# Reordered engine queues in the two attention groups of a four-layer transformer kernel

## The edit

All ten order tables (five engines, two groups) are replaced by new permutations of the same steps. Instructions, their number, shapes and tiles stay as they are. Because K may now come after V on TensorE or before it, GpSimd's CS step, which overwrites the context that both read, also waits for K of the unit before. The PSUM bank of a shared step is given out by its place in the TensorE list, so it moves along. In the tables K of a unit now mostly stands ahead of V and earlier among the S and T steps of the units before; S and T steps of different units alternate less in places; many RS steps stand later.

The diff, cut to the parts that matter (the first group's TensorE start, the stretches around units 3 and 15 of the second group on TensorE, its start on the DMA queue, and VectorE's list around RS of units 0 and 12):

```diff
 ORDERS = {
     "L0": {
...
-        "pe": """XT0.0 K0.0 V0.0 K1.0 Q0.0 Q1.0 V1.0 XT0.1 ANY0.4 V2.0 ANY0.5 Q0.1 Q1.1 XT0.2 K0.1 V0.1 Q0.2 K1.1 V1.1
-            Q1.2 V2.1 S0.0 S1.0 XT0.3 S2.0 S3.0 S4.0 Q0.3 S5.0 Q1.3 S6.0 S7.0 K0.2 S8.0 S9.0 NM0.0 K1.2 S10.0 S11.0
-            T0.0 T1.0 S12.0 T2.0 S13.0 T3.0 S14.0 T4.0 S15.0 T5.0 S0.1 S1.1 AV0.0 NM1.0 S2.1 AV1.0 S3.1 T6.0 T7.0
...
+        "pe": """XT0.0 K0.0 K1.0 V0.0 V1.0 Q0.0 Q1.0 V2.0 XT0.1 Q0.1 Q1.1 V0.1 XT0.2 V1.1 V2.1 ANY0.4 ANY0.5 K0.1 K1.1
+            Q0.2 Q1.2 XT0.3 S0.0 S1.0 S2.0 S3.0 S4.0 S5.0 S6.0 S7.0 S8.0 K0.2 S9.0 NM0.0 S10.0 Q0.3 Q1.3 S11.0 K1.2
+            T0.0 S12.0 T1.0 S13.0 S14.0 T2.0 T3.0 S15.0 T4.0 T5.0 NM1.0 AV0.0 T6.0 S0.1 S1.1 T7.0 AV1.0 S2.1 S3.1
...
     "L2": {
-        "sp": """CL0.2 CL0.3 WL0.4 KD0.0 QD0.0 KR0.0 QR0.0 QD0.1 KD0.1 QR0.1 KR0.1 QD0.2 WL1.4 CL0.12 KD0.2 QD0.3 CL0.13
...
+        "sp": """CL0.2 CL0.3 KD0.0 WL0.4 CL0.12 QD0.0 KR0.0 QR0.0 KD0.1 QD0.1 CL0.13 WL1.4 KR0.1 QR0.1 QD0.2 KD0.2 QR0.2
...
-            RS1.0 RS2.0 NMS1.1 KL0.3 S1.2 RS3.0 RS4.0 RS5.0 S2.2 KL1.3 S3.2 RS6.0 W0.8 S4.2 RS7.0 S5.2 RS8.0 S6.2
...
+            RS0.0 W0.8 RS1.0 RS2.0 RS3.0 RS4.0 RS5.0 S0.2 S1.2 S2.2 S3.2 S4.2 S5.2 RS6.0 S6.2 S7.2 S8.2 NMD0.2 RS7.0
...
+            S8.15 NMD0.15 S9.15 RS7.12 S10.15 NMS0.15 S11.15 S12.15 S13.15 S14.15 S15.15 RS8.12 NMD1.15 RS9.12 BR0.14
...
-            T0.1 S9.1 V2.2 T1.1 S10.1 T2.1 S11.1 OT0.0 T3.1 S12.1 T4.1 S13.1 S14.1 T5.1 O0.0 S15.1 S0.2 AV0.1 K0.3
-            NM1.1 S1.2 AV1.1 K1.3 T6.1 S2.2 T7.1 S3.2 S4.2 T8.1 S5.2 T9.1 T10.1 S6.2 T11.1 S7.2 S8.2 AV2.1 S9.2 AV3.1
...
-            S15.13 T4.13 O0.12 T5.13 S0.14 S1.14 NM1.13 K0.15 S2.14 AV0.13 T6.13 S3.14 K1.15 T7.13 S4.14 T8.13 S5.14
...
+            AV1.0 T8.0 T9.0 T10.0 T11.0 AV2.0 S0.1 S1.1 AV3.0 S2.1 V0.2 V1.2 V2.2 S3.1 S4.1 BT0.0 S5.1 S6.1 S7.1 S8.1
+            K0.3 K1.3 S9.1 S10.1 NM0.1 OT0.0 S11.1 S12.1 T0.1 T1.1 S13.1 T2.1 S14.1 T3.1 S15.1 T4.1 T5.1 O0.0 NM1.1
...
+            S11.13 V0.14 V1.14 V2.14 S12.13 T0.13 S13.13 T1.13 BT0.12 S14.13 T2.13 T3.13 S15.13 T4.13 K0.15 K1.15
+            XT0.15 NM1.13 T5.13 OT0.12 S0.14 S1.14 S2.14 S3.14 T6.13 Q0.15 Q1.15 T7.13 T8.13 S4.14 S5.14 AV0.13 T9.13
...
                     context_is_there(pool, un)
                     if prev:
+                        pool.wait_ge(*sg.after("k_psum", prev))
                         pool.wait_ge(*sg.after("v_psum", prev))
                     pool.tensor_copy(cH[:, :, 0:SC], context(un)).then_inc(sg["c_hi"], 1)
```

More of the change, by code:

```diff
@@ L479 @@
     "L0": {
[L480 to L484, removed]
-            CS0.9 STAT0.9 CS0.10 STAT0.10 CS0.11 STAT0.11""",
@@ L486 @@
[L486 to L530, removed]
@@ new lines @@
+        "sp": """FL0.1 CL0.2 ML0.4 ML0.5 WL0.4 KD0.0 QD0.0 CL0.3 ML0.6 ML0.7 KR0.0 QR0.0 QD0.1 KD0.1 CL0.8 QR0.1 KR0.1
+            QD0.2 KD0.2 QR0.2 KR0.2 QD0.3 CL0.9 KD0.3 QR0.3 KR0.3 QD0.4 KD0.4 QR0.4 KR0.4 QD0.5 KD0.5 QR0.5 KR0.5
+            ML0.8 WL0.8 QD0.6 KD0.6 QR0.6 ML0.9 KR0.6 QD0.7 KD0.7 QR0.7 CL0.10 KR0.7 KD0.8 ML0.10 KR0.8 QD0.8 CL0.11
+            QR0.8 KD0.9 ML0.11 KR0.9 QD0.9 KD0.10 QR0.9 WX0.8 KR0.10 QD0.10 QR0.10 KD0.11 KR0.11 QD0.11 QR0.11""",
+        "pool": """VC0.0 STAT0.0 STAT0.1 CS0.1 STAT0.2 STAT0.3 STAT0.4 STAT0.5 CS0.2 CS0.3 STAT0.6 STAT0.7 CS0.8 STAT0.8
+            CS0.9 STAT0.9 CS0.10 STAT0.10 CS0.11 STAT0.11""",
@@ new lines @@
+        "act": """W0.0 W1.0 W2.0 W3.0 XT0.0 K0.0 K1.0 V0.0 V1.0 V2.0 XT0.1 V0.1 XT0.2 V1.1 V2.1 K0.1 K1.1 XT0.3 K0.2 NMS0.0
+            K1.2 T0.0 T1.0 T2.0 T3.0 T4.0 T5.0 NMS1.0 T6.0 T7.0 AV0.0 T8.0 T9.0 T10.0 T11.0 AV1.0 NMS0.1 V0.2 V1.2
+            V2.2 T0.1 T1.1 OT0.0 T2.1 T3.1 K0.3 NMS1.1 T4.1 T5.1 K1.3 W0.4 T6.1 T7.1 AV0.1 T8.1 T9.1 T10.1 T11.1
+            AV1.1 NMS0.2 V0.3 V1.3 W1.4 W2.4 T0.2 OT0.1 T1.2 T2.2 T3.2 XT0.4 T4.2 T5.2 V2.3 NMS1.2 K0.4 T6.2 T7.2
+            AV0.2 T8.2 T9.2 T10.2 T11.2 NMS0.3 T0.3 T1.3 AV1.2 V0.4 XT0.5 OT0.2 T2.3 T3.3 NMS1.3 T4.3 T5.3 K0.5 T6.3
+            T7.3 T8.3 T9.3 T10.3 NMS0.4 T11.3 T0.4 T1.4 AV0.3 AV1.3 NMS1.4 V0.5 T2.4 T3.4 OT0.3 AV0.4 AV1.4 XT0.6
+            W3.4 NMS0.5 T0.5 T1.5 V0.6 OT0.4 K0.6 AV0.5 NMS1.5 T2.5 T3.5 AV1.5 XT0.7 OT0.5 V0.7 K0.7 W0.8 W1.8 W2.8
+            NMS0.6 XT0.8 T0.6 T1.6 K0.8 K1.8 AV0.6 NMS1.6 T2.6 T3.6 AV1.6 V0.8 NMS0.7 V1.8 V2.8 T0.7 T1.7 AV0.7 K0.9
+            NMS1.7 K1.9 OT0.6 T2.7 T3.7 XT0.9 AV1.7 V0.9 V1.9 V2.9 K0.10 OT0.7 K1.10 NMS0.8 W3.8 T0.8 T1.8 T2.8 T3.8
+            T4.8 T5.8 AV0.8 NMS1.8 XT0.10 T6.8 T7.8 T8.8 T9.8 T10.8 T11.8 NMS0.9 AV1.8 V0.10 V1.10 V2.10 T0.9 T1.9
+            T2.9 T3.9 T4.9 T5.9 K0.11 NMS1.9 K1.11 T6.9 T7.9 OT0.8 T8.9 T9.9 AV0.9 XT0.11 T10.9 T11.9 AV1.9 V0.11
+            V1.11 NMS0.10 V2.11 T0.10 T1.10 T2.10 T3.10 T4.10 T5.10 OT0.9 AV0.10 NMS1.10 T6.10 T7.10 T8.10 T9.10
+            T10.10 T11.10 AV1.10 NMS0.11 T0.11 T1.11 T2.11 T3.11 T4.11 T5.11 OT0.10 NMS1.11 AV0.11 T6.11 T7.11 T8.11
+            T9.11 T10.11 T11.11 AV1.11 OT0.11""",
@@ new lines @@
+        "dve": """STAT0.0 W0.0 STAT0.1 W1.0 W2.0 W3.0 XL0.0 KL0.0 KL1.0 QS0.0 QH0.0 QL0.0 STAT0.2 XL0.1 QS0.1 STAT0.3 XL0.2
+            MM0.4 MM0.5 ANS0.4 ANS0.5 ANM0.4 ANM0.5 QH0.1 QL0.1 KL0.1 KL1.1 QS0.2 XL0.3 S0.0 S1.0 QH0.2 S2.0 S3.0
+            S4.0 S5.0 S6.0 S7.0 S8.0 NMD0.0 QL0.2 S9.0 KL0.2 NMS0.0 QS0.3 S10.0 S11.0 S12.0 KL1.2 S13.0 S14.0 S15.0
+            NMD1.0 NMS1.0 S0.1 S1.1 QH0.3 S2.1 S3.1 S4.1 S5.1 S6.1 S7.1 QL0.3 NMD0.1 S8.1 S9.1 NMS0.1 S10.1 BR0.0
+            BN0.0 S11.1 S12.1 S13.1 S14.1 S15.1 NMD1.1 OL0.0 NMS1.1 OX0.0 KL0.3 RS0.0 S0.2 RS1.0 S1.2 KL1.3 W0.4
+            RS2.0 S2.2 RS3.0 S3.2 RS4.0 S4.2 RS5.0 S5.2 RS6.0 S6.2 RS7.0 S7.2 RS8.0 NMD0.2 RS9.0 S8.2 NMS0.2 RS10.0
+            S9.2 BR0.1 RS11.0 BN0.1 STAT0.4 S10.2 W1.4 W2.4 S11.2 S12.2 S13.2 OL0.1 S14.2 S15.2 S0.3 NMD1.2 S1.3
+            XL0.4 S2.3 S3.3 S4.3 OX0.1 AMB0.4 RS0.1 QS0.4 NMS1.2 QH0.4 RS1.1 QL0.4 RS2.1 KL0.4 RS3.1 S5.3 RS4.1 S6.3
+            RS5.1 S7.3 RS6.1 NMD0.3 RS7.1 S8.3 NMS0.3 RS8.1 S9.3 RS9.1 S10.3 RS10.1 S11.3 RS11.1 S12.3 STAT0.5 BR0.2
+            S13.3 BN0.2 S14.3 S15.3 XL0.5 NMD1.3 S0.4 QS0.5 OL0.2 QH0.5 NMS1.3 QL0.5 S1.4 KL0.5 NMD0.4 S2.4 NMS0.4
+            OX0.2 S3.4 RS0.2 NMD1.4 RS1.2 AMB0.5 RS2.2 AMB0.6 NMS1.4 RS3.2 RS4.2 RS5.2 BR0.3 RS6.2 BN0.3 RS7.2 MM0.6
+            RS8.2 RS9.2 ANS0.6 RS10.2 ANM0.6 RS11.2 S0.5 STAT0.6 OL0.3 S1.5 BR0.4 NMD0.5 XL0.6 NMS0.5 W3.4 BN0.4 S2.5
+            OX0.3 QS0.6 RS0.3 QH0.6 RS1.3 QL0.6 RS2.3 OL0.4 RS3.3 S3.5 KL0.6 NMD1.5 RS4.3 OX0.4 NMS1.5 RS5.3 AMB0.7
+            RS6.3 RS7.3 RS8.3 MM0.7 RS9.3 RS10.3 ANS0.7 RS11.3 RS0.4 STAT0.7 RS1.4 ANM0.7 RS2.4 RS3.4 BR0.5 RS4.4
+            BN0.5 RS5.4 XL0.7 RS6.4 RS7.4 RS8.4 RS9.4 RS10.4 OL0.5 RS11.4 QS0.7 STAT0.8 QH0.7 QL0.7 OX0.5 S0.6 S1.6
+            KL0.7 NMD0.6 W0.8 NMS0.6 W1.8 W2.8 XL0.8 S2.6 S3.6 KL0.8 NMD1.6 KL1.8 NMS1.6 RS0.5 AMB0.8 MM0.8 RS1.5
+            RS2.5 ANS0.8 RS3.5 S0.7 S1.7 QS0.8 NMD0.7 QH0.8 RS4.5 QL0.8 NMS0.7 RS5.5 S2.7 RS6.5 S3.7 RS7.5 NMD1.7
+            RS8.5 BR0.6 RS9.5 BN0.6 RS10.5 ANM0.8 KL0.9 NMS1.7 RS11.5 KL1.9 STAT0.9 OL0.6 MM0.9 AMB0.9 OX0.6 ANS0.9
+            RS0.6 XL0.9 RS1.6 ANM0.9 RS2.6 RS3.6 RS4.6 RS5.6 RS6.6 RS7.6 QS0.9 S0.8 QH0.9 S1.8 QL0.9 S2.8 S3.8 S4.8
+            S5.8 S6.8 BR0.7 RS8.6 BN0.7 S7.8 KL0.10 NMD0.8 S8.8 KL1.10 OL0.7 NMS0.8 S9.8 S10.8 RS9.6 S11.8 S12.8
+            RS10.6 S13.8 S14.8 S15.8 RS11.6 NMD1.8 STAT0.10 OX0.7 W3.8 NMS1.8 S0.9 S1.9 S2.9 XL0.10 S3.9 S4.9 S5.9
+            MM0.10 S6.9 ANS0.10 S7.9 RS0.7 NMD0.9 RS1.7 AMB0.10 QS0.10 NMS0.9 QH0.10 S8.9 S9.9 QL0.10 RS2.7 ANM0.10
+            S10.9 S11.9 S12.9 S13.9 S14.9 RS3.7 S15.9 RS4.7 NMD1.9 RS5.7 BR0.8 NMS1.9 KL0.11 RS6.7 BN0.8 KL1.11 RS7.7
+            AMB0.11 RS8.7 RS9.7 RS10.7 RS11.7 OL0.8 STAT0.11 S0.10 S1.10 MM0.11 S2.10 XL0.11 ANS0.11 S3.10 S4.10
+            OX0.8 QS0.11 S5.10 QH0.11 S6.10 QL0.11 S7.10 S8.10 NMD0.10 S9.10 NMS0.10 S10.10 S11.10 S12.10 BR0.9
+            S13.10 S14.10 BN0.9 S15.10 RS0.8 NMD1.10 RS1.8 ANM0.11 OL0.9 NMS1.10 RS2.8 RS3.8 OX0.9 S0.11 S1.11 S2.11
+            S3.11 S4.11 S5.11 S6.11 S7.11 S8.11 NMD0.11 RS4.8 S9.11 NMS0.11 S10.11 S11.11 S12.11 S13.11 BR0.10 S14.11
+            BN0.10 S15.11 RS5.8 NMD1.11 RS6.8 RS7.8 NMS1.11 OL0.10 RS8.8 RS9.8 RS10.8 RS11.8 RS0.9 RS1.9 OX0.10 RS2.9
+            RS3.9 RS4.9 RS5.9 RS6.9 RS7.9 RS8.9 RS9.9 RS10.9 RS11.9 RS0.10 RS1.10 RS2.10 RS3.10 RS4.10 RS5.10 RS6.10
+            RS7.10 RS8.10 RS9.10 RS10.10 RS11.10 BR0.11 BN0.11 OL0.11 OX0.11 RS0.11 RS1.11 RS2.11 RS3.11 RS4.11
+            RS5.11 RS6.11 RS7.11 RS8.11 RS9.11 RS10.11 RS11.11""",
@@ new lines @@
+        "pe": """XT0.0 K0.0 K1.0 V0.0 V1.0 Q0.0 Q1.0 V2.0 XT0.1 Q0.1 Q1.1 V0.1 XT0.2 V1.1 V2.1 ANY0.4 ANY0.5 K0.1 K1.1
+            Q0.2 Q1.2 XT0.3 S0.0 S1.0 S2.0 S3.0 S4.0 S5.0 S6.0 S7.0 S8.0 K0.2 S9.0 NM0.0 S10.0 Q0.3 Q1.3 S11.0 K1.2
+            T0.0 S12.0 T1.0 S13.0 S14.0 T2.0 T3.0 S15.0 T4.0 T5.0 NM1.0 AV0.0 T6.0 S0.1 S1.1 T7.0 AV1.0 S2.1 S3.1
```

(22 more changed lines are left out.)

194 lines of the change are left out of this document (86 added, 108 removed).

## The computation

```python
def reference(x, ctx, masks, weights):
    # L0: cross-attention only, weights quantised to three values
    x = x + attend(layer_norm(x), ctx, ctx) @ Wo + bo
    # L1: self-attention, cross-attention with a mask, mixture of experts
    h = x + mha(rmsnorm(x), self, tgt_mask)
    h = h + mha(rmsnorm(h), ctx, src_mask)
    x = h + moe_ffn(rmsnorm(h))          # 1 shared + 8 experts
    # L2: cross-attention on the normalised context, feed-forward with gelu
    x = x + attend(layer_norm(x), layer_norm(ctx), layer_norm(ctx)) @ wo + bo
    x = x + gelu(layer_norm(x) @ w1 + b1) @ w2 + b2
    # L3: causal self-attention, cross-attention, feed-forward with gelu
    x = x + attend(layer_norm(x), causal) @ proj
    x = x + attend(layer_norm(x), ctx, ctx) @ ca_proj
    x = x + gelu(layer_norm(x) @ fc + fc_b) @ proj + proj_b
    return x

# attend, per head: softmax(q @ k.T / 4 [+ mask]) @ v
```

## The kernel as it stood

| | |
|---|---|
| median of 3 runs | 894.72 us (893.55 to 896.76) |
| span of the profiled execution, slowest core | 888.6 us (cores 876.9 to 888.6) |
| TensorE busy | 707.6 us, 80% |
| TensorE weight loads | 620.3 us, 70% |
| VectorE busy | 538.8 us, 61% |
| ScalarE busy | 438.0 us, 49% |
| GpSimd busy | 80.7 us, 9% |
| mean granted clock, die 0 / die 1 | 0.879 / 0.883 |

### Profiler output for the unedited kernel

How to read it: one execution, slowest core, us unless ns; L and a number is a source line. 1 busy time by engine, 2 the same in 40 slices (tenths; PEclk the granted TensorE clock), 3 DMA queues, 4 the chain that set the end, 5 groups by cost and what they waited for, 6 DMA issues and landing times. The chain is left out here.

```text
span 888.6 us, 15899 instructions; the slowest of 8 cores (876.9 to 888.6 us)
## 1 busy us (share of the span) xinstructions
PE 707.6 (80%) x5746; PEld 620.3 (70%) x5746; DVE 538.8 (61%) x1571; ACT 438.0 (49%) x939; POOL 80.7 (9%) x82
## 2 busy tenths in 40 slices
...
GB/s 158 189 166 172 82 101 96 122 147 177 145 85 119 1 126 146 53 117 112 114 150 48 1 18 166 199 193 88 24 38 36 135 88 139 142 176 111 21 1 21
...
## 3 DMA queue, kind: packets, MB, share of 16 engines
...
## 5 line engine op out<-in xcount | busy, mean ns | idle before, releaser
L1304 PE MATMUL psum<-kS,qS 128*112 128x376 f32 (+1 forms) x384 | 128.0, 392 | 79.1 <-DMA qS<-q_scratch 34.0
L1304 PEld LDWEIGHTS psum<-kS,qS 128*112 128x112 f32 x384 | 69.3, 206 | 98.8 <-issue 38.9
L1330 PE MATMUL psum<-qS,kS 128*125 128x224 f32 (+1 forms) x448 | 102.0, 320 | 11.4 <-DVE qS L1119 5.1
L1330 PEld LDWEIGHTS psum<-qS,kS 128*125 128x125 f32 (+1 forms) x448 | 80.9, 209 | 30.3 <-DVE qS L1119 9.8
L1103 DVE TENSOR_REDUCE L2mx<-psum 112x1 f32<-112x375 f32 x128 | 67.9, 540 | 55.2 <-PE psum L1304 54.5
L181 PE MATMUL psum<-MOEw2H,MOEhH 128*112 128x256 f32 x288 | 81.1, 282 | 2.0 <-DVE x_all L1566 2.0
L181 PE MATMUL psum<-MOEw2L,MOEhH 128*112 128x256 f32 x288 | 80.9, 281 | 0.0
L181 PE MATMUL psum<-MOEw2H,MOEhL 128*112 128x256 f32 x288 | 80.8, 281 | 0.0
L999 ACT ACTIVATE L0P<-psum 125x448 f32<-125x448 f32 (+1 forms) x112 | 58.4, 547 | 37.9 <-PE psum L1330 20.3
L1470 ACT ACTIVATE MOEhf<-psum 128x448 f32<-128x448 f32 x72 | 39.8, 553 | 68.4 <-PE psum L181 64.4
L999 ACT ACTIVATE L2P<-psum 125x448 f32<-125x448 f32 (+1 forms) x112 | 58.4, 547 | 22.8 <-PE psum L1330 18.1
...
## 6 DMA issues: line engine op xcount, KB each, us to landing
...
```

Source lines behind the costliest of these rows:

```text
L1304: ins = pe.matmul(PS[0:S, 2 + k % 2, n * y.KP:(n + 1) * y.KP], qS[:, un.par, h // 2, h % 2, :], kS[:, un.par, h // 2, 0:y.KP], start=n == ...
L1330: ins = pe.matmul(PS[0:y.KS, k % 2, 2 * S * n:2 * S * (n + 1)], kS[:, un.par, j, kt * y.KS:(kt + 1) * y.KS], qS[:, un.par, j, :, :], start ...
```

## On the chip

New time over old: 0.969, so faster.

| | before | after |
|---|---|---|
| median, us | 895.74 | 866.97 (863.06 to 870.57) |
| ratio of the times | 1 | 0.969 (0.965 to 0.973) |
| profiled span, us | 888.6 | 866.2 |
| TensorE busy, us | 707.6 | 712.8 |
| second group, span minus its start, mean of 8 cores, us | 360.3 | 334.0 |

What follows compares the result with a forecast made beforehand. No engine is full in the attention groups; TensorE idles mostly at first S steps awaiting q and k from scratch, 68.3 us. 13 + 11 - 10 - 5 = 9 us less, 894.7 - 9 = 886 us, range 868 to 903.

Steps and rivals of the forecast that it cites:

- The reason that it gave for a gain: Attention groups: K of units 3 and 15 placed ahead of ten to fifteen steps, scratch trips starting 5 us or more sooner.
- 10 us for S and T steps that alternate less: Cross-attention units: one in eight of a unit's 16 maxima no longer covered, about 1 us a unit over 15 units.
- 5 us for steps that stand later: Later RS steps push the next layer's start and the last feed-forward units start later: 5 us lost on both.
- The stalls at units 3 and 15 go nearly whole, 13 us: Second group: the 7.5 us TensorE stall at S of unit 3 and a like one at unit 15 nearly vanish.
- A fifth of the other 53 us of waits for scratch data goes, 11 us: Attention groups: of TensorE's other waits at S for q and k from scratch, 53 us, a fifth goes, 11 us.

## Review

### Why the direction was right and the size was not

The forecast was 886 us with a range of 868 to 903; the kernel took 867 us, 28 us less than before where 9 less were forecast, and just outside the range. The reason that it gave for a gain was right in its direction, and the costs that it set against the gain (10 us for S and T steps that alternate less, 5 us for steps that stand later) are the step that failed: neither showed.

**The main cause of the gain, as far as the runs isolate one, is K's place in the lists of the second attention group.** K and q of a unit go to DRAM scratch and back before its first score step S, and the trip takes 18 us from k's last low half to S. In the kernel before, K of unit 3 stood behind the first S of unit 2 on TensorE, and its low half behind the same S on VectorE. Each engine runs its list in order, and that S itself waited for its own unit's data; so one trip could start only when the trip before it had ended. Five kernels side by side, second group alone, mean of 8 cores:

| | length, us | TensorE busy, us | idle, us | clock |
|---|---|---|---|---|
| kernel before | 360.3 | 284.3 | 76.0 | 0.843 |
| before, K of units 3 and 15 ahead of the S of the unit before | 348.4 | 281.9 | 66.5 | 0.856 |
| the same, K of units 12 to 14 ahead too, last weights late | 343.2 | 277.4 | 65.8 | 0.869 |
| changed kernel, K of units 3 and 15 put back | 343.2 | 278.2 | 65.0 | 0.872 |
| changed kernel | 334.0 | 278.5 | 55.5 | 0.880 |

With K of units 3 and 15 alone moved, the kernel before went to 882.8 us, ratio 0.986 (0.982 to 0.991), and its second group became 11.9 us shorter. With K of just these two put back in the changed kernel, its second group grew by 9.2 us and the time to 876.9 us. In either set of tables this one move is worth 9.5 us of idle time. It is thus 9 to 12 of the 26 us. Moving K of units 12 to 14 ahead as well, together with late weight loads that alone gave nothing (ratio 0.999, 0.995 to 1.002), brought the old tables to 343.2 us, 17 of the 26; but its time, 882.2 us, can't be told from 882.8, and nearly all of this further step is busy time of TensorE. The changed kernel without the early K of units 3 and 15 is also 17 us shorter than the kernel before, so the other moves of the change carry as much as K or more, and the runs don't part them.

The trace shows this order at work. TensorE's stalls at S of units 2, 3 and 15 in the kernel before, from its timeline (start us, us, engine, line, what; in brackets the idle time before it and its releaser):

```profile
601.28 0.66 PE L1304 MATMUL psum<-kS,qS 128*112 128x376 f32 x1 [5.75 <-DMA qS<-q_scratch]
603.14 0.68 PE L181 MATMUL psum<-cH,L2wh 128*128 128x376 f32 x1
...
627.02 0.62 PE L1304 MATMUL psum<-kS,qS 128*112 128x376 f32 x1 [7.47 <-issue]
...
827.02 0.62 PE L1304 MATMUL psum<-kS,qS 128*112 128x376 f32 x1 [6.28 <-issue]
```

TensorE stood still for 5.75 us for S of unit 2, with K of unit 3 (the matmul of cH and L2wh) two steps behind it in the list. K didn't need that wait: in the kernel where it alone was moved its last matmul started at 596.33 us, the stalled S at 601.81, and its write went out 11.5 us sooner. Then TensorE stood 7.5 us for S of unit 3, whose k was late. In the changed kernel the write of k goes out 20.7 us earlier (588.80 us instead of 609.48), and the stalls of the same three steps are 3.2, 1.9 and 3.7 us:

```profile
599.12 0.40 PE L1305 MATMUL psum<-kS,qS 128*112 128x376 f32 x1 [3.17 <-issue]
...
614.37 0.94 PE L1305 MATMUL psum<-kS,qS 128*112 128x376 f32 x2 [1.87 <-issue]
...
807.15 0.97 PE L1305 MATMUL psum<-kS,qS 128*112 128x376 f32 x2 [3.73 <-DMA qS<-q_scratch]
```

The Trainium skill, PSUM — Partial Sum Buffer, "Engine vs sequencer instructions", says that the queues of ScalarE, VectorE and GpSimd are strict FIFO and that matmuls start and complete in program order. The trace agrees: the K matmul started at 603.14 us, behind the stalled S at 601.28.

Point by point:

- *The stalls at units 3 and 15 go nearly whole, 13 us.* Right in size, and partly by luck. With K of these two alone moved, the second group was 11.9 us shorter and the time about 12 to 13 us. But the two stalls fell only from 7.5 and 6.3 us to 4.6 and 2.8 us, by 6.4 us; the rest came from shorter waits at other S steps and from 2.5 us less busy time of TensorE. In the changed kernel 1.9 and 3.7 us of them are left. K of unit 3 passed 18 and 21 TensorE steps, K of unit 15 passed 9 and 13 (ten to fifteen were said), and the write of unit 3 went out 20.7 us sooner where 5 or more were said.
- *A fifth of the other 53 us of waits for scratch data goes, 11 us.* Right in sum and off in place. On the profiled core all waits of S for its data fell from 68.3 to 47.5 us, by 20.8 us where 24 were forecast for both terms. But 11.8 of these fell in the first group, where they bought no time (314.1 us to the experts before, 314.6 after, mean of the cores): idle time fell there by 7 us, and TensorE's busy time for the same work rose by 7.6 us, as its granted clock fell from 0.866 to 0.847. All six kernels with the old tables of the first group are busy 225.2 to 228.3 us up to the experts, the two with the new ones 233.7 and 234.7. Only 9.0 us fell in the second group, whose idle time on that core fell by 17.9 us (77.5 to 59.6): other waits became shorter too.
- *S and T alternate less: 10 us lost.* **This is the term that failed.** It didn't show. Maxima or exponentials that nothing covers would make TensorE wait for them. In the second group it waited 4.3 us for maxima after and 6.0 before, and 4.6 us for exponentials after and 6.2 before. VectorE's wait for S also fell, from 54.5 to 38.4 us. Only ScalarE waited more for a cross-attention T, 23.4 against 18.1 us, which is idle time of ScalarE and no wait of TensorE. Putting two T steps and more of the unit before ahead of a waiting S, beside K, which leaves five S steps in a row, changed the second group by 1.2 us and the time by nothing that can be measured.
- *Late RS steps and a late last feed-forward: 5 us lost.* Also absent. The delay is there: the first normalised token of the first feed-forward layer comes 92.3 us after the group's start, 86.2 before, and that of the last one 293.6 against 287.6. But neither shows at the end. From the k read of unit 15 to the end it is 72.6 us after and 71.5 before: TensorE has 5.0 us more work left there (57.0 us busy against 52.0), and it goes into time in which it stood idle before.

With both losses struck out, the forecast's own sum is 24 us less, 871 us. The error was to charge every drawback that could be seen in the lists at a full price, without a row that showed it on the path, and to spread the price over 15 units (the kernel has 16 of them). The sum also has no term for TensorE's clock. Over the whole span that cost little, but it hides two amounts of opposite sign, 7.6 us lost in the first group and 5.9 won in the second.

What stays open: 9 of the 26 us that no variant of the old tables reached, and how the 17 before them divide. On the profiled cores the changed kernel reads k of unit 3 at 76.9 us after the group's start and the old tables with all K early at 83.5, and from there to the end both take 262 to 263 us; so most of the open part lies ahead of that read. There the changed kernel finishes T of unit 1, which frees the shared buffer, at 601 us instead of 612. Copying a part of this (NM, AV and two T steps ahead of S) into the old tables gave 3.1 us at unit 3 and lost 1.7 at unit 15. A share of up to a few us for the first group's tables is not resolved by the times either: with the second group's new tables alone the ratio was 0.973 (0.966 to 0.980) against 0.969 (0.965 to 0.973). Why the granted clock was lower in the first group after the change is open too.
